# Layer 0's gathers in thirds: GpSimd's filler work spread behind three split products

### What is the reference?

```python
e = jnp.stack([tbl_0[ids[:, 0]], ..., tbl_38[ids[:, 38]]], axis=1)      # (2048, 39, 16)
x0 = xk = e
for idx, (W, b) in enumerate([(w0, b0), (w1, b1), (w2, b2)]):           # 39x39, 39x64, 39x64 -> 128
    z = relu(jnp.einsum('bhd,bkd,hks->bsd', x0, xk, W) + b[None, :, None])
    if idx != 2:
        xk = z[:, :64, :]
        direct.append(z[:, 64:, :])
    else:
        direct.append(z)
z = jnp.sum(jnp.concatenate(direct, axis=1), axis=-1)                   # (2048, 256)
h = jnp.concatenate([z, dense_ctx], axis=1)
y = relu(relu(h @ W_top1 + b_top1) @ W_top2 + b_top2) @ W_top3
```

### What was edited?

In a tile in which GpSimd has gathers as filler work, they are no longer issued in one run between the second product and its low part. They are cut into three nearly equal groups, one between each split product and its low part: a share of 12 becomes 4, 4, 4 and one of 16 becomes 5, 5, 6. Which fields a tile fetches (`shares`), their number and the gathers that stand behind a whole tile's work are as before; the four gathers of block 1 in the very first tile stay behind the second product.

```diff
                 multiply(sprod0, 0, sprod0_ready)
+                if before_low:
+                    before_low(0)
                 subtract_high(0)
                 pool.wait_ge(lo0_ready, S0 * g + 1)
                 multiply(sprod0, 1, sprod0_ready)
                 if before_low:
-                    before_low()
+                    before_low(1)
                 subtract_high(1)
                 pool.wait_ge(l0_used, N0 * g)
                 multiply(prod0, 3, prod0_ready)
                 pool.wait_ge(lo0_ready, S0 * g + 2)
                 multiply(sprod0, 2, sprod0_ready)
+                if before_low:
+                    before_low(2)
                 if between:
                     between()
                 subtract_high(2)
...
-                    def fetch_rows():
-                        gather(range(sum(shares[:t]), sum(shares[:t + 1])))
+                    def fetch_rows(part=None):
+                        first, n = sum(shares[:t]), shares[t]
+                        if part is not None:
+                            first, n = first + part * n // S0, (part + 1) * n // S0 - part * n // S0
+                        gather(range(first, first + n))
...
-                            filler = lambda: gather(range(BLOCK1[0], BLOCK1[1]))
+                            filler = lambda part: gather(range(*BLOCK1) if part == 1 else ())
```

### What did one profiled run look like?

The page is one execution under the profiler, slowest core; times in us unless marked ns, Lnnn a source line. Parts: engine busy times, 40 slices in busy tenths (PEclk is TensorE's granted clock), DMA queues, the critical chain, the costliest instruction groups (busy, mean ns, idle before and its releaser), DMA issues.

```text
span 2571.4 us, 27765 instructions
## 1 busy us (share of the span) xinstructions
PE 2456.9 (96%) x7872; PEld 1477.1 (57%) x7872; DVE 2208.3 (86%) x1873; ACT 1101.8 (43%) x1284; POOL 1750.4 (68%) x1262
## 2 busy tenths in 40 slices
PE   0599899999999999999999999999999999999999
PEld 0355566666666666666666666666666666666643
DVE  1497799999999999999999999999999999999940
ACT  0244344444444444444444444444444444444422
POOL 6667677786777678776777678677767877555210
PEclk9899999999999999999999999999999999999999
DMA  7857666887777677877776788776766788657310
GB/s 209 239 163 227 207 202 183 232 210 211 208 226 215 203 204 208 226 209 215 203 239 199 182 233 217 213 202 221 223 201 199 208 221 228 208 192 229 116 50 0
DMA packets 302381, 513.26 MB, mean 200 GB/s; under 512 B 31481, under 2 KB 67182, under 8 KB 302348
## 3 DMA queue, kind: packets, MB, share of 16 engines
q1 hardware_dynamic: 281420, 505.77, 67.1%
q0 software_dynamic: 20928, 7.12, 2.8%
HBM read 489.05 MB, written 32.06 MB: 203 GB/s over the span
## 4 chain that ended last, share of the span: by engine, by line
PE 89%; POOL 1%; DMA 1%; issue 1%; DVE 1%; ACT 0%; SPq 0%; POOLq 0%; ACTq 0%; DVEq 0%
PE z L864 44%; PE z L826 13%; PE z L827 13%; PE z L831 13%; PE z L887 2%; PE z L961 1%; DMA xroll<-x_transposed 1%; POOL emb L449 1%; DVE p_lo L742 1%; PE tp L820 0%; PE z L949 0%; PE z L951 0%; DVE prod L735 0%; PE z L950 0%; POOL sprod L482 0%
## 5 line engine op out<-in xcount | busy, mean ns | idle before, releaser
L864 PE MATMUL z<-prod,w 128*128 128x512 f32 x2816 | 1306.9, 594 | 0.0
L607 ACT ACTIVATE p_hi<-sprod 128x1024 fp32r<-128x1024 f32 x576 | 588.9, 1022 | 874.6 <-DVE sprod L735 865.5
L826 PE MATMUL z<-p_hi,w_hi 128*128 128x512 f32 (+1 forms) x1536 | 862.6, 562 | 39.8 <-ACT p_hi L590 21.5
L735 DVE TENSOR_TENSOR prod<-z,xbc 128x1024 f32<-128x1024 f32 x704 | 849.8, 1215 | 0.0
L742 DVE TENSOR_TENSOR p_lo<-sprod,p_hi 128x1024 fp32r<-128x1024 f32 x576 | 705.6, 1225 | 128.4 <-ACT p_hi L607 125.7
L864 PEld LDWEIGHTS z<-prod,w 128*128 128x128 f32 x2816 | 534.4, 190 | 450.8 <-issue 398.5
L735 DVE TENSOR_TENSOR sprod<-z,xbc 128x1024 f32<-128x1024 f32 x576 | 709.7, 1232 | 70.6 <-ACT z L574 41.1
L489 POOL TENSOR_TENSOR p_lo<-sprod,p_hi 120x1024 fp32r<-120x1024 f32 x189 | 450.8, 2385 | 432.2 <-ACT p_hi L590 431.3
L449 POOL DMA_INDIRECT emb<-tbl,idx x624 | 596.8, 956 | 193.9 <-issue 172.2
L827 PE MATMUL z<-p_hi,w_lo 128*128 128x512 f32 (+1 forms) x1536 | 609.4, 397 | 0.0
L831 PE MATMUL z<-p_lo,w_hi 128*128 128x512 f32 (+1 forms) x1536 | 516.3, 397 | 12.3 <-POOL p_lo L489 11.9
(11 more groups left out here) (52 smaller groups left out, 328.6 us busy)
## 6 DMA issues: line engine op xcount, KB each, us to landing
xbc<-x_transposed SPq DMA_DIRECT2D x192, 768.0 KB, 11.4
xroll<-x_transposed SPq DMA_DIRECT2D x192, 512.0 KB, 11.0
xbc<-x_transposed SPq DMA_DIRECT2D x192, 512.0 KB, 12.1
xbc<-x_transposed SPq DMA_DIRECT2D x64, 1024.0 KB, 8.7
x_transposed<-xT SPq DMA_DIRECT2D x64, 312.0 KB
xroll<-x_transposed SPq DMA_DIRECT2D x64, 256.0 KB, 13.1
xbc<-x_transposed SPq DMA_DIRECT2D x64, 256.0 KB, 11.8
x<-x_transposed SPq DMA_DIRECT2D x192, 80.0 KB
```

The costliest lines, as they stand in the source:

```text
L607: nc.scalar.activation(p_hi[:, u.buf, :, :], sprod[:, :, :], ACT.Copy).then_inc(hi_ready, 1)
L735: nc.vector.tensor_tensor(out[:, 0:n, :], xk[:, :].unsqueeze(1).to_broadcast([P, n, COLS]), xbc[:, b, c:c + n, :], ALU.mult).then_inc(read ...
L826: nc.tensor.matmul(out, w_hi, hi, start=start, stop=False)
L864: last = nc.tensor.matmul(z[:, :], w[n][:, u.chunk + j - SPLIT_CHUNKS[n], :], prod[:, u.buf, j, :], start=begin and j == 0, stop=end and j ...
```

### How fast was the old version?

| what | value |
| --- | --- |
| median of 3 runs | 2572.46 us |
| the profiled execution: its own time / its span | 2573.19 us / 2571.4 us |
| TensorE matmul busy | 2456.9 us (96%) |
| VectorE busy | 2208.3 us (86%) |
| GpSimd busy | 1750.4 us (68%), 624 gathers 596.8 us of it |
| ScalarE busy | 1101.8 us (43%) |
| TensorE's share of the chain that ended last | 89% |
| granted TensorE clock, mean of the span | 0.992 |

### What was predicted before the run?

The prediction took TensorE to bound the kernel, with gains only in block 0's last two tiles: net 4 us in the first and 0.5 in the second, so 2572.5 less 4.5 gives 2568.0 us, range 2558 to 2572.5.

### Did it help?

About level: a run takes 0.28% less time than it did.

| | before | after |
| --- | --- | --- |
| median of 9 runs | 2572.74 us (2571.05 to 2574.35) | 2565.83 us (2563.03 to 2567.74) |
| ratio, 95% interval | | 0.9972 (0.9962 to 0.9983) |
| the profiled execution's span | 2571.4 us | 2565.8 us |

The account below looks back on a forecast made before the run.

Parts of the forecast that it names:

- Steady tiles give nothing: Later blocks' tiles: TensorE never idles, two take 73.06 us, so spreading gathers there only fills GpSimd's own waits.
- The danger that ScalarE would come late in every steady tile: Steady tiles: low part of product 0 or 2 arrives late; 0.2 us in 45 tiles is 9 us, 2581; slower 0.04.
- The first tile's stall of 3.31 us goes: Block 0's first 16-gather tile: second low part ends near 220.4, before TensorE's need near 225.8; about 6 us with clock loss.
- A new stall behind ScalarE, about 2 us: After the first tile's six gathers: next product ready only near 239, ScalarE holds up layer 2's rounding; net gain 4 us.
- The second tile gains 0.5 us: Block 0's second 16-gather tile: GpSimd full from 237 us, third low part 7 us late; stall moves, keeps its size.
- the gain passes 0.2% only if the pause lands where GpSimd waits anyway, or vanishes: GpSimd's gathers: the 7.21 us gap must land in a GpSimd wait or vanish; then up to 14 us go.
- The pause of 7 us stays: Block 0's second 16-gather tile: the 7.21 us gap among GpSimd's gathers was expected to stay somewhere in the stream.
- the case that the pause vanishes or lands elsewhere: GpSimd's gathers: the 7.21 us gap vanishes or lands where GpSimd waits anyway; up to 14 us go.

### Why the prediction held, and which of its steps did not

**The cause.** In block 0's last two tiles, with 16 gathers each, TensorE goes on when GpSimd's chain of products, gathers and low parts lets it. (A low part is what is left of a product after ScalarE has rounded it; GpSimd makes three in each tile, one behind each split product.) The chain starts at 197 to 200 us, when the first product's data has come. It ends with the third low part of the second tile, which is what TensorE waits for once the gathers are spread. The traces give the account below, where "thirds" means that a tile's gathers are spread in three groups. The chain is from the first product's start to the third low part's end; the lag is from there to the matmuls that close the tile.

| thirds in | chain, us | pause in it | chain without pause | lag | two tiles |
| --- | --- | --- | --- | --- | --- |
| no tile (before) | 87.00 | 7.21 | 79.79 | 9.70 | 90.45 |
| neither of the two tiles, only later blocks | 87.61 | 7.89 | 79.72 | 9.70 | 91.06 |
| first tile only | 85.73 | 8.87 | 76.86 | 9.98 | 89.46 |
| second tile only | 86.85 | 9.15 | 77.70 | 7.59 | 88.20 |
| both, loop unchanged | 83.20 | 7.75 | 75.45 | 7.58 | 84.53 |
| whole change | 84.14 | 8.69 | 75.45 | 7.37 | 84.38 |
| whole change and 64 empty instructions | 83.55 | 8.06 | 75.49 | 7.53 | 84.83 |

The two tiles' time is chain and lag less the time by which the chain starts ahead of the tiles, 6.24 or 6.25 us in all these traces but that of the whole change, which had 7.13 us.

Two things make the gain. Gathers now stand where GpSimd had waited for ScalarE's roundings, 1.23 us in the first tile and 2.82 us in the second: the chain is 4.3 us shorter (79.79 to 75.45). And in the second tile TensorE is no longer held at the second low part, behind all 16 gathers, but at the third, with the work between the two already done: the lag is 2.1 us shorter (9.70 to 7.58). Together 6.5 us, with the pause left out, whose length changes from one execution to the next; the measured change of the median is 6.9 us, with an interval of 4.4 to 9.8 us (0.17% to 0.38% of 2572.7). For the second tile alone the same account gives 2.1 us from the chain and 2.1 us from the lag, 4.2 us, and 4.2 us were measured. For the first tile alone it gives 2.9 us less 0.3 us, 2.6 us, and 3.35 us were measured (interval 1.0 to 5.7 us). The account held in the strongest test too. Eight fields of block 1 were loaded by SyncE in place of GpSimd, so that the pause of about 8 us fell behind the two tiles. They then took 76.07 us in place of 84.38 us, and the kernel fell from 2565.83 to 2559.09 us.

**Steady tiles give nothing: right.** The forecast was that TensorE never idles in the tiles of the later blocks, so nothing can be gained or lost there. With the thirds in the loop over these blocks alone the kernel took 2573.45 us against 2573.6 us (ratio 0.9999, 0.999 to 1.0008). Two steady tiles take 73.06 us in both kernels. The danger that ScalarE would come late in every steady tile did not arise: its waits for GpSimd's products fell from 145.5 to 32.4 us between 300 and 2300 us.

**The first tile's stall of 3.31 us goes: right, and its clock loss with it.** The second low part was forecast to end near 220.4 us. It ended at 221.93 us in an execution whose chain began 1.7 us later. The granted clock of that tile rose from 0.96 to 0.99 and TensorE's busy time fell from 38.93 to 37.02 us. The forecast had about 6 us for this and 4 us after the new stall; the tile got 5.5 us shorter with the whole change and 4.6 us with the thirds in block 0 alone.

**A new stall behind ScalarE, about 2 us: right in kind, too large.** With the thirds in block 0 alone TensorE waited 0.91 us for ScalarE's rounding of layer 2, and the tile took 37.98 us, 1.5 us over a steady one of 36.47 us. In the profiled execution of the whole change TensorE came late to this tile and the wait didn't show at all, though ScalarE waited 4.11 us for the product of GpSimd behind the six gathers.

**The second tile gains 0.5 us, because GpSimd is already a full chain from 237 us on and the stall only moves to the third low part: this step failed.** The stall did move, and from 8.55 us it went to 8.08 us. But GpSimd did have free time: the first low part of that tile had waited 2.82 us for ScalarE, a wait that the trace before the change shows at 242.90 us. The tile's own length did change by the forecast size, 47.85 to 47.30 us, but the pause in it was 1.5 us longer, and the agreement hides the mechanism. With the thirds in the second tile alone the kernel gained 4.2 us, and in the first tile alone 3.35 us. What TensorE gains early in the first tile it gives back in the second unless the chain behind it gets shorter: with the first tile alone changed, its tile was 4.6 us shorter and the next one 3.6 us longer. Pricing each stall by itself made a sum of 4.5 us where 6.9 us were measured, with 4 us of it for the first tile, where spreading the gathers in the second tile is worth about as much. So the forecast of 2568.0 us was 2.2 us high; that it came so near is in part luck. It had also said that the gain passes 0.2% only if the pause lands where GpSimd waits anyway, or vanishes. The pause did neither, and the kernel is faster by 0.28%.

**The pause of 7 us stays: right.** Before the change GpSimd stood idle for 7.21 us ahead of one gather of the second tile, where 0.30 us is usual, and the trace shows nothing that it waited for. The forecast was that this pause stays somewhere in the stream of gathers. It stands ahead of the same gather in every kernel with the full number of gathers ahead of it, and took 7.2 to 9.2 us. 64 empty instructions ahead of it didn't move it, eight gathers fewer did. As it lies in the chain, its length adds to the time of the two tiles, and it is most of what is left: the two tiles of the changed kernel are 84.38 us, and 76.07 us (38.02 + 38.05) without it, where two steady ones are 73.06 us. The forecast had up to 14 us for the case that the pause vanishes or lands elsewhere; with the pause moved behind the two tiles and the gathers spread the kernel took 14.9 us less than the kernel before.

**What TensorE's clock adds.** The matmul of 120 x 512 behind the wait of 8.08 us took 0.79 us, where the same one takes 0.40 us elsewhere, and the granted clock of that tile was 0.89, against 1.00 in steady tiles: part of it ran at 1.2 GHz instead of 2.4. The second tile had the same clock of 0.89 before the change and the same busy time, 39.24 and 39.22 us, so what the clock gave back, 1.9 us, lies in the first tile. The Trainium skill (TensorE: Matmul & The Clock Gate, Part 1) says that the throttled state is the default and activity releases it. This trace agrees: the clock fell behind the 8.08 us wait and was 1.00 again in the steady tiles.

### What carries over to other kernels?

When a helper engine, as GpSimd is here, runs in order and feeds a bottleneck engine that keeps catching up with it, don't price the stalls one by one: follow the helper's chain from where it starts to the last piece that is needed, count its own waits inside, and ask which piece the bottleneck is held at. Filler work costs nothing only where the helper waits anyway, so spread it over those waits, and keep it from standing ahead of the piece that is needed first. A short start phase can hold the whole gain of a change that acts in every steady tile: compare windows of equal work before looking at totals. Compare the stretches that the change does not touch as well: here they differed by 2.6 us at the start and 2.0 us at the end between two profiled executions, for a gain of 6.9 us.

### What did the hardware show that was not expected?

- GpSimd paused once ahead of its 114th transfer: 7.2 to 9.2 us at 255 to 275 us, 2.63 us at 310 us when two of the 113 before it were stores. From there to the last gather none had more than 0.5 us of such idle time before it, in any of the eight traces. What it waits for stays open. In the changed kernel the DMA engines moved nothing in the last 1.3 us of the pause of 8.69 us, so it outlasted the transfers that were under way.
- Each gather holds GpSimd for 0.95 us and 0.30 us more. By the Trainium skill (Perfetto Trace Analysis, DMA Instruction — SWDGE (GPSIMD)) the record of such an instruction ends when its descriptors are written, not when the data has moved. No run here timed the landing of one gather.
- TensorE's clock fell for some short waits and not for others. Up to the end of block 0's first tile with 16 gathers, tiles with waits of 0.91 to 1.92 us had a granted clock of 1.00, and those with 2.35 us and 3.29 to 3.31 us had 0.96. At the end of the kernel, where TensorE waits for the dense input, the size of the wait did not decide it: behind waits of 3.10, 3.20 and 3.57 us the first four small matmuls took 1.02 us together, behind 3.20, 3.25, 3.29, 3.33 and 3.52 us they took 0.60 us. In the two executions shown that made a difference of 2.0 us, with a clock of 0.90 against 1.00 in the stretch behind it.
